# Attention over the columns of an image: Wfc moved onto v, products in f16 halves, x added by DMA

## The edit

- TensorE multiplies v with Wfc ahead of the attention (four f32 matmuls of 128 columns, `fv`), so the result of the attention product `u` only needs a bias and a ReLU. v itself is now projected as q and k are, three passes of 512 columns.
- fv and the transposed probabilities are split into f16 halves by ScalarE (hi) and VectorE (lo), and `u` is made of twelve f16 matmuls of 256 columns, where eight f32 ones of 256 columns stood.
- VectorE writes relu(u + bfc) from PSUM over x; x is added to it again by a DMA with accumulation, from HBM, which GpSimd issues in chunks of 1 MB during steps 2 to 9 of the next sample (after the last step for the last sample). Stores and the next loads follow chunk by chunk.
- ScalarE now makes both q and k, their hi halves too; GpSimd divides the probabilities of both columns by their sums; the projections run two steps ahead, and the halves of q and k have two buffers.

The diff below is cut. It keeps the lines that stay or are new in the step functions; the lines that they replace are those of the functions shown above.

```diff
+        q_hi = [sb(f"q_hi{n}", [C, H, PAIR], F16) for n in range(2)]
+        q_lo = [sb(f"q_lo{n}", [C, H, PAIR], F16) for n in range(2)]
+        k_hi = [sb(f"k_hi{n}", [C, H, PAIR], F16) for n in range(2)]
+        k_lo = [sb(f"k_lo{n}", [C, H, PAIR], F16) for n in range(2)]
+        v32 = [sb(f"v32_{n}", [C, H, PAIR]) for n in range(2)]
+        fv_hi = [sb(f"fv_hi{n}", [128, PAIR * HALVES, C], F16) for n in range(2)]
+        fv_lo = [sb(f"fv_lo{n}", [128, PAIR * HALVES, C], F16) for n in range(2)]
         probs = [[sb(f"probs{n}_w{w}", [128, HALVES, H]) for w in range(PAIR)] for n in range(2)]
...
+        shift = [sb(f"shift{n}", [C, 1]) for n in range(2)]
+        q_ps, k_ps, vf_ps, u_ps = bank("q_ps"), bank("k_ps"), bank("vf_ps"), bank("u_ps")
+        q_hw, k_hw, v_hw = (t[:, :].rearrange("c (h w) -> c h w", w=PAIR) for t in (q_ps, k_ps, vf_ps))
+        u_hw = u_ps[:, :].rearrange("c (w h) -> c h w", w=PAIR)
         s_ps = [bank(f"s_ps{w}") for w in range(PAIR)]
+        t_ps = ctx.enter_context(nc.psum_tensor("t_ps", [128, PAIR, HALVES, H], F32))
...
                     s = s0 + buf
+                    for c in range(CHUNKS):
+                        sp.wait_ge(x_added[c], (s + 1) * 16)
+                        store(s, buf, c)
+                        load(s + 2, buf, c)
...
+            def qkv_passes(m, n):
+                return [(wT_hi[:, m, :], x_hi[n][:, :, :]), (wT_lo[:, m, :], x_hi[n][:, :, :]),
+                        (wT_hi[:, m, :], x_lo[n][:, :, :])]
             def step(i, par):
                 nxt = 1 - par
+                if live(i - 1):
+                    wait(pe, pT_lo_done, i - 1)
+                    for w in range(PAIR):
+                        wait(pe, probs_done[w], i)
+                        for a in range(HALVES):
+                            for b in range(HALVES):
+                                last = nc.tensor.transpose(t_ps[:, w, b, a * 128:(a + 1) * 128],
+                                                           probs[nxt][w][:, a, b * 128:(b + 1) * 128], ident[:, :])
+                    last.then_inc(t_in_psum, 1)
+                if live(i):
+                    wait(pe, q_lo_done, i + 1)
                     wait(pe, k_lo_done, i + 1)
                     for w in range(PAIR):
                         wait(pe, exp_done[w], i)
                         for a in range(HALVES):
                             rows = slice(a * 128, (a + 1) * 128)
                             last = product(s_ps[w][:, a * H:(a + 1) * H],
+                                           [(q_hi[par][:, rows, w], k_hi[par][:, :, w]),
+                                            (q_hi[par][:, rows, w], k_lo[par][:, :, w]),
+                                            (q_lo[par][:, rows, w], k_hi[par][:, :, w])])
                         last.then_inc(s_in_psum[w], 1)
+                if live(i + 2):
+                    wait(pe, x_lo_done, i + 3)
+                    if not live(i):
+                        wait(pe, v32_done, i + 2)
+                    wait(pe, fv_lo_done, i + 1)
+                    product(v_hw, qkv_passes(2, par)).then_inc(v_in_psum, 1)
+                    wait(pe, q32_done, i + 2)
+                    product(q_hw, qkv_passes(0, par)).then_inc(q_in_psum, 1)
+                    wait(pe, k32_done, i + 2)
+                    product(k_hw, qkv_passes(1, par)).then_inc(k_in_psum, 1)
                 if live(i + 1):
+                    wait(pe, v32_done, min(i + 3, N) if isinstance(i, int) else i + 3)
+                    if not live(i + 2):
+                        wait(pe, fv_lo_done, i + 1)
+                    for t in range(PAIR * HALVES):
+                        w, tok = t // HALVES, slice(t % HALVES * 128, (t % HALVES + 1) * 128)
+                        last = nc.tensor.matmul(vf_ps[:, t * C:(t + 1) * C], v32[nxt][:, tok, w], wT[:, 3, :],
+                                                start=True, stop=True)
+                    last.then_inc(fv_in_psum, 1)
                 if live(i - 1):
+                    wait(pe, fv_lo_done, i)
+                    wait(pe, y_done, i - 1)
+                    wait(pe, pT_lo_done, i)
                     for w in range(PAIR):
+                        last = product(u_ps[:, w * H:(w + 1) * H],
+                                       [(values[nxt][:, w * HALVES + b, :], pT[:, w, b, :]) for b in range(HALVES)
+                                        for values, pT in ((fv_hi, pT_hi), (fv_lo, pT_hi), (fv_hi, pT_lo))])
+                    last.then_inc(u_in_psum, 1)
...
+            def step(i, par, buf, p, s):
                 nxt = 1 - par
+                if live(i):
+                    wait(act, fv_in_psum, i + 1)
+                    wait(act, u_in_psum, i - 1)
+                    nc.scalar.activation(fv_hi[par][:, :, :].rearrange("p t c -> p (t c)"), vf_ps[:, :],
+                                         ACT.Copy).then_inc(fv_hi_done, 1)
                 if live(i - 1):
+                    wait(act, u_in_psum, i - 1)
+                    wait(act, t_in_psum, i)
+                    nc.scalar.activation(pT_hi[:, :, :, :].rearrange("p w b h -> p (w b h)"),
+                                         t_ps[:, :, :, :].rearrange("p w b h -> p (w b h)"),
+                                         ACT.Copy).then_inc(pT_hi_done, 1)
+                if live(i):
+                    for w in range(PAIR):
+                        wait(act, max_done[w], i + 1)
+                        wait(act, t_in_psum, i - 1)
+                        wait(act, rsum_done[w], i)
+                        for a in range(HALVES):
+                            last = nc.scalar.activation(probs[par][w][:, a, :], s_ps[w][:, a * H:(a + 1) * H], ACT.Exp,
+                                                        bias=negmax[w][:, a:a + 1], accum_out=sums[w][:, a:a + 1])
+                        last.then_inc(exp_done[w], 1)
                 if live(i + 2):
+                    wait(act, q_in_psum, i + 3)
+                    wait(act, q_lo_done, i + 2)
                     nc.scalar.activation(q32[:, :, :], q_hw, ACT.Relu, bias=bq_scaled[:, :],
                                          scale=SCALE).then_inc(q32_done, 1)
+                    wait(act, q32_done, i + 3)
+                    wait(act, s_in_psum[1], i + 1)
+                    nc.scalar.activation(q_hi[par][:, :, :], q32[:, :, :], ACT.Copy).then_inc(q_hi_done, 1)
+                    wait(act, k_in_psum, i + 3)
+                    wait(act, k_lo_done, i + 2)
+                    nc.scalar.activation(k32[:, :, :], k_hw, ACT.Relu, bias=b_raw[:, 1:2]).then_inc(k32_done, 1)
+                    wait(act, k32_done, i + 3)
+                    nc.scalar.activation(k_hi[par][:, :, :], k32[:, :, :], ACT.Copy).then_inc(k_hi_done, 1)
+                if live(i + 3):
+                    wait(act, xn_done, i + 4)
                     wait(act, k_in_psum, i + 2)
+                    nc.scalar.activation(x_hi[nxt][:, :, :], xn[nxt][:, :, :], ACT.Copy).then_inc(x_hi_done, 1)
...
+            def add_x(s, buf, c):
+                nc.gpsimd.dma_start(X[buf][:, c * CHUNK:(c + 1) * CHUNK], x_dram[s, :, c * CHUNK:(c + 1) * CHUNK],
+                                    accum_op=ALU.add).then_inc(x_added[c], 16)
+            def step(i, par, buf, p, s):
                 nxt = 1 - par
+                if isinstance(p, int) and p == 28 and not (isinstance(s, int) and s == B - 1):
+                    normaliser(s + 1, 1 - buf)
+                if live(i + 1):
+                    wait(pool, q_hi_done, i + 2)
+                    nc.gpsimd.tensor_tensor(q_lo[nxt][:, :, :], q32[:, :, :], q_hi[nxt][:, :, :],
+                                            ALU.subtract).then_inc(q_lo_done, 1)
+                    wait(pool, k_hi_done, i + 2)
+                    nc.gpsimd.tensor_tensor(k_lo[nxt][:, :, :], k32[:, :, :], k_hi[nxt][:, :, :],
+                                            ALU.subtract).then_inc(k_lo_done, 1)
+                if live(i):
+                    for w in range(PAIR):
+                        wait(pool, rsum_done[w], i + 1)
+                        nc.gpsimd.tensor_tensor(
+                            probs[par][w][:, :, :], probs[par][w][:, :, :],
+                            rsum[w][:, :].rearrange("p (a o) -> p a o", o=1).to_broadcast([128, HALVES, H]),
+                            ALU.mult).then_inc(probs_done[w], 1)
+                if live(i + 3):
+                    wait(pool, x_hi_done, i + 4)
+                    nc.gpsimd.tensor_tensor(x_lo[nxt][:, :, :], xn[nxt][:, :, :], x_hi[nxt][:, :, :],
                                             ALU.subtract).then_inc(x_lo_done, 1)
+                if isinstance(p, int) and 2 <= p < 2 + CHUNKS and not (isinstance(s, int) and s == 0):
+                    if p == 2:
+                        pool.wait_ge(y_done, s * PAIRS)
+                        pool.sem_inc(sample_done, 1)
+                    add_x(s - 1, 1 - buf, p - 2)
...
```

(135 more changed lines are left out.)

238 lines of the change are left out of this document (42 added, 196 removed).

## The program it belongs to

```python
def reference(x, wq, bq, wk, bk, wv, bv, wfc, bfc):          # names shortened
    def _conv1x1_relu(x, w, b):
        y = jnp.einsum('oc,bchw->bohw', w, x) + b[None, :, None, None]
        return jax.nn.relu(y)
    r = _gn(x)                                               # 32 groups, eps 1e-5
    q = _conv1x1_relu(r, wq, bq).transpose(0, 3, 2, 1)
    k = _conv1x1_relu(r, wk, bk).transpose(0, 3, 2, 1)
    v = _conv1x1_relu(r, wv, bv).transpose(0, 3, 2, 1)
    attn = jnp.einsum('bwhc,bwgc->bwhg', q, k) / jnp.sqrt(C)
    attn = jax.nn.softmax(attn, axis=-1)
    out = jnp.einsum('bwhg,bwgc->bwhc', attn, v).transpose(0, 3, 2, 1)
    return x + _conv1x1_relu(out, wfc, bfc)
```

## Baseline

| what | value |
|---|---|
| time, median of 3 runs (3482.24 to 3755.28) | 3484.9 us |
| the profiled execution's own time | 3481.28 us |
| its span | 3479.5 us |
| PE (TensorE) busy | 3400.3 us, 98% |
| DVE (VectorE) busy | 3259.7 us, 94% |
| ACT (ScalarE) busy | 3076.8 us, 88% |
| POOL (GpSimd) busy | 2286.0 us, 66% |
| a 1 MB load of x, issue to landing | 7.3 us median, x128 |
| a 1 MB store of out, issue to landing | 9.4 us median, x128 |

### One profiled run, no edit

One profiled execution on the slowest core, in us unless ns is written; L12 is line 12 of the kernel. 1 busy time (PEld: TensorE's weight loads), 2 busy tenths in 40 slices (PEclk: granted clock), 3 DMA queues, 4 the chain that ended last, 5 costly groups with the idle time before them and its releaser, 6 DMA issues.

```text
span 3479.5 us, 75733 instructions
## 1 busy us (share of the span) xinstructions
PE 3400.3 (98%) x25094; PEld 2584.7 (74%) x25094; DVE 3259.7 (94%) x6904; ACT 3076.8 (88%) x7682; POOL 2286.0 (66%) x2070
## 2 busy tenths in 40 slices
PE   5999999999999999999999999999999999999996
PEld 3777777777777777777777777777777777777775
DVE  7999999999999999989999999999999999999885
ACT  4999999899998999989999899998999989999996
POOL 3666666666666666666666666666666666666664
PEclk9999999999999999999999999999999999999998
DMA  4004040040400404013040210403004040040202
GB/s 196 0 0 193 0 178 15 0 193 0 193 0 31 162 0 193 0 70 123 0 193 0 113 81 0 193 0 155 39 0 193 0 193 0 23 170 0 97 0 97
DMA packets 38090, 269.33 MB, mean 77 GB/s; under 512 B 4737, under 2 KB 5250, under 8 KB 5250
## 3 DMA queue, kind: packets, MB, share of 16 engines
q1 hardware_dynamic: 38018, 268.72, 19.5%
HBM read 134.48 MB, written 134.22 MB: 77 GB/s over the span
## 4 chain that ended last, share of the span: by engine, by line
PE 89%; DVE 7%; issue 1%; ACT 1%; POOL 0%; SPq 0%; DMA 0%; DVEq 0%; POOLq 0%; ACTq 0%
PE o_ps L203 24%; PE s_ps L203 19%; PE vf_ps L203 18%; PE t_ps L246 11%; PE q_ps L203 9%; PE k_ps L203 8%; DVE negmax_w L448 1%; DVE o_lo L452 1%; DVE x_sample L487 1%; DVE probsT_w L467 1%; DVE probs_w L429 1%; DVE pieces L373 1%; DVE v L437 0%; ACT q L305 0%; ACT k L308 0%
## 5 line engine op out<-in xcount | busy, mean ns | idle before, releaser
L340 POOL TENSOR_TENSOR probs_w<-probs_w,rsum_w 128x512 f32<-128x512 f32 x512 | 533.1, 1041 | 715.0 <-DVE rsum_w L443 715.0
L203 PE MATMUL o_ps<-probsT_w,v 128*128 128x256 f32 x4096 | 977.6, 381 | 0.5 <-ACT probsT_w L311 0.5
L284 ACT ACTIVATE probs_w<-s_ps,negmax_w 128x256 f32<-128x256 f32 x2048 | 947.6, 493 | 0.0
L203 PEld LDWEIGHTS o_ps<-probsT_w,v 128*128 128x128 f32 x4096 | 735.5, 189 | 206.2 <-ACT probsT_w L311 117.1
L350 POOL TENSOR_TENSOR k_lo<-k,k_hi 128x512 f16<-128x512 f32 x512 | 593.4, 1159 | 414.4 <-DVE k_hi L464 414.4
L448 DVE TENSOR_REDUCE negmax_w<-s_ps 128x2 f32<-128x512 f32 x1024 | 673.3, 679 | 4.0 <-PE s_ps L203 4.0
L305 ACT ACTIVATE q<-q_ps,bq_scaled 128x512 f32<-128x512 f32 x512 | 352.4, 688 | 322.1 <-PE q_ps L203 322.1
L346 POOL TENSOR_TENSOR x_lo<-xn,x_hi 128x512 f16<-128x512 f32 x512 | 596.7, 1166 | 1.6 <-ACT x_hi L296 1.6
L352 POOL TENSOR_TENSOR q_lo<-q,q_hi 128x512 f16<-128x512 f32 x512 | 597.4, 1167 | 0.0
L203 PE MATMUL s_ps<-k_hi,q_hi 128*128 128x256 f16 x2048 | 563.2, 275 | 6.0 <-POOL q_lo L352 5.9
L246 PEld LDWEIGHTS t_ps<-ident,probs_w 128*128 128x128 f32 x4096 | 478.8, 141 | 113.6 <-POOL probs_w L340 13.6
(11 more groups left out here) (67 smaller groups left out, 6856.2 us busy)
## 6 DMA issues: line engine op xcount, KB each, us to landing
x_sample<-in_x SPq DMA_DIRECT2D x128, 1024.0 KB, 7.3
out_x<-x_sample SPq DMA_DIRECT2D x128, 1024.0 KB, 9.4
w_raw<-in_L_conv_wq SPq DMA_DIRECT2D x1, 64.0 KB
w_raw<-in_L_conv_wk SPq DMA_DIRECT2D x1, 64.0 KB
w_raw<-in_L_conv_wv SPq DMA_DIRECT2D x1, 64.0 KB
w_raw<-in_L_conv_wfc SPq DMA_DIRECT2D x1, 64.0 KB
b_raw<-in_L_conv_bq SPq DMA_DIRECT2D x1, 0.5 KB
b_raw<-in_L_conv_bk SPq DMA_DIRECT2D x1, 0.5 KB
```

The source lines that it names most:

```text
L203: last = nc.tensor.matmul(psum, stationary, moving, start=(n == 0), stop=(n == len(pairs) - 1))
L284: last = nc.scalar.activation(probs[par][w][:, a, :], s_ps[w][:, a * H:(a + 1) * H], ACT.Exp, bias=negmax[w][:, a:a + 1], accum_out=sums[w ...
L340: nc.gpsimd.tensor_tensor(probs[nxt][1][:, :, :], probs[nxt][1][:, :, :], rsum[1][:, :].rearrange("p (a o) -> p a o", o=1).to_broadcast([1 ...
```

## Timing with the edit

The edit cost 5.6% of the run time.

The kernel with the change takes 3679.98 us (median of 4, 3679.75 to 3680.55) where the kernel before takes 3484.1 us (median of 4): 1.056 times as long, 95% interval 1.0544 to 1.0585. One of those four runs before, 3755.28 us, was a slow one, and the ratio is taken without it. The profiled execution has a span of 3678.3 us, 198.8 us over the 3479.5 us of the one before.

A forecast was written before the change was run, and what follows sets the result against it. The prediction took a ring through ScalarE and VectorE, about 6.8 us a step, to bound the kernel: 3485 + 92 for 512 steps + 20 at the end gives about 3600 us, range 3430 to 3690.

The forecast's parts named there:

- The ring through ScalarE: Once-a-step loop over ScalarE and VectorE, fv_hi round to fv_hi: about 6.8 us, 0.18 over the old step, 92 us in all.
- the end: After the last step, the last sample's x is added ahead of its stores: about 20 us more.
- TensorE's relief: Cheaper u, v and fv take about 8% of the span off TensorE, which alone would need some 6.1 us a step.
- the other way that the prediction named: VectorE and ScalarE overlap more, ring under TensorE's 6.1 us: about 3250 us; faster by over 2% got 0.18.

## Afterwards

### Why the prediction was right, and where its sizes were off

The kernel became 199 us slower for two causes. Adding x by DMA cost 124 us: 82 inside the steps, because of the place of its issue in GpSimd's order, and 42 at the end. The ring through ScalarE cost 76 us: a loop of instructions on ScalarE and VectorE, each waiting for the one before it, that takes longer than TensorE's work. The prediction had the ring and the end, and not the 82 us. The measured 3680 us lie inside its range of 3430 to 3690, but only just; the direction did not hang on the missing term, for with the issue moved, which takes the 82 us away, the kernel was still 1.034 times as long.

**The ring through ScalarE sets the step: right.** The prediction said that fv_hi, fv_lo, the first maximum, four exponentials, q, q_hi, k, k_hi and x_hi form a ring that closes once a step, in about 6.8 us with handovers. Measured, 6.78 us in the steps without adds, against 6.59 to 6.60 us before, when TensorE set the step; no single term was off by more than 0.08 us, so this is not luck. Two cuts show it: with k_hi cut by 0.21 us on ScalarE the step fell to 6.56 us, and with fv_lo cut by 0.27 us on VectorE it fell to 6.50 us, each by what was cut, the second to a step as short as TensorE's own work allows; with half of k_lo, some 0.5 us, taken off GpSimd it stayed at 6.77 us. Without any adding of x, the 511 steps took 3469.3 us, 76 us more than the 3393.2 us before; the prediction had 92. The rest is that the kernel before loses more in the few longer steps of each sample than this one: its mean step is 3393.2/511 = 6.64 us, over the usual 6.59, this one's 3469.3/511 = 6.79, over 6.77.

**TensorE's relief: mis-sized.** The prediction had TensorE down to some 6.1 us a step, with "fv about half of the eight transposes, 5.5%", which is about 0.36 us of a 6.62 us step. fv took 1.00 us: its four f32 products stand in the trace as eight rows of 128 columns, and they cost more than the eight transposes' 0.88. Before, the product with Wfc came behind the attention and in f16 halves, three passes of 512 columns. In the trace before it stands ahead of the next pair's `o`, the f32 product of v with the probabilities (four calls in the source and eight rows in the trace; the section on the change counts the rows):

```profile
1704.54 0.38 PE L203 MATMUL vf_ps<-o_hi,wT_hi 128*128 128x512 f16 x1
...
1705.18 1.90 PE L203 MATMUL o_ps<-probsT_w,v 128*128 128x256 f32 x8
1706.92 0.22 PE L203 MATMUL vf_ps<-wT_hi,x_hi 128*128 128x128 f16 x1
```

So Wfc took 0.64 us and `o` 1.74. Twelve f16 passes brought `o` down to the 1.31 us of `u`, but fv is 0.36 us dearer than the product it replaces and takes most of that back. TensorE's work is 6.49 us a step, 0.1 under the old one. With the ring broken (k_hi back on VectorE) six steps in a row took 6.48 us each. So the other way that the prediction named, 3250 us, was out of reach: the steps alone would be 511 x 6.48 = 3311 us, and 3479.5 - 3393.2 = 86 us lay outside the steps before.

**The adds in mid-run: the term that was missing.** The prediction counted the adds of x at the end only. During the last 15 samples, in which the sample before is added, they cost 82 us inside the steps: nine steps a sample take 7.32 us and not 6.78. Their cause is not their bytes. An issue takes 0.61 us on GpSimd ahead of q_lo, so the divisions of the probabilities start just before VectorE's xn, and xn ends 2.41 us later, after both, in place of 0.57. With the issue moved into GpSimd's pause ahead of x_lo, and the same bytes moved, xn was back at 0.57, these steps at 6.77, and the time at 3599.6 us, 80 us less. That this is the forecast 3600 us is luck: the ring cost 16 us less than forecast and the end 22 us more, which nearly cancel.

The Trainium skill, on the page "SBUF — State Buffer", section "Who interferes with whom", says that VectorE, when it runs in a mode that uses two ports, contends with GpSimd for a shared pair of SBUF ports, and that whichever issues first has the pair for its whole instruction while the other fully blocks. The 2.41 us against 0.57 agree with that for xn, though xn waited through two of GpSimd's instructions; that xn took 0.57 us when it started 0.80 us into the pair, where one division alone takes 1.04, does not follow from it. No run here shows in which mode xn ran or which port it was.

**The end: right in kind, half in size.** About 20 us were forecast for adding the last sample's x ahead of its stores, from the landing time of plain loads. It was 42 us: the end grew from 22.6 to 64.4 us, and without the adds it was 22.6 us again. At the end an add took twice the DMA engines' time of a store of the same bytes, 41 us against 21, which the loads' rows did not tell.

So 92 + 20 = 112 us were forecast; 76 + 82 + 42 less 1 at the start, 199 us, came.

### What to carry to other kernels

Before work is taken off the busiest engine, follow the fixed order of every other engine once around a step and add up the starts: where a ring closes in a step and is longer than the busiest engine's own work, its length is the step, however idle each engine in it looks, and one long operation moved from one engine to another may open one ring and close a longer one. A product in full precision is to be priced from rows of the same precision and shape, by the rows the trace shows and not by the calls in the source. A DMA that GpSimd issues costs its place in GpSimd's order (0.61 us here): put it where that engine waits anyway.

### What the runs showed of the hardware

- xn, an f32 operation from SBUF to SBUF on VectorE, took 2.41 us when it started 0.22 us into GpSimd's pair of divisions, 1.92 us when it started about 0.7 us into it (half of k_lo taken off GpSimd), and 0.57 us when it started 0.80 us into it. VectorE's measuring of x, which also reads SBUF, kept to 0.67 to 0.70 us.
- A DMA with accumulation into SBUF cost twice the time of a plain store on the DMA engines: 59.6% against 29.8% of the same 69 us, for 8.39 MB each. While it ran beside loads and stores, the steps were no longer than without it (6.77 us with it, 6.78 without).
- Matmul busy time says little here. Fourteen steps of 6.78 us show TensorE busy for 94.31 of 94.90 us, and fourteen of 6.50 us (fv_lo halved) for 91.00 of 91.00: 99% and 100%. The Trainium skill, on the page "Trainium Kernel Development and Optimization", section "Best Practices", says to judge the distance to roofline by utilisation (MFU) and the busy share of weight loads, and not by matmul busy time. The trace agrees as far as weight loads go: they are 74% of the slower stretch and 77% of the faster one.
